# Decoder layer with a state-space scan: prologue order, weight passes of ScalarE, and the last two pairs of chunk 3

### What does this kernel compute?

```
# 1: selective scan; DI=512 channels, N=16 states, H=256
hs, gate = split(x @ Win.T); hs = silu(conv4(hs) + bconv)
dt_in, Bm, Cm = split(hs @ Wx.T); dt = softplus(dt_in @ Wdt.T + bdt)
h_t = exp(-exp(A_log) * dt_t) * h_{t-1} + dt_t * Bm_t * hs_t     # 512 x 16 states
y = (sum_n h_t[n] * Cm_t[n] + hs * D) * silu(gate)
x = layernorm(x + y @ Wout.T)
# 2: attention without tokens' own keys: G = softmax(q k^T) of ctx (256 x 256), q = ctx@Wq.T + bq, k = ctx@Wk.T + bk
x = layernorm(x + x @ G.T)
# 3: FFN with ternary weights (scale = 1/mean|W|, round, clip to -1..1) and 8-bit activations
x = layernorm(x + bitlinear(silu(bitlinear(x, W1)), W2))
```

### What does the change do?

- Prologue: the load of `ident` goes from fourth place to behind `wdt`; ScalarE does the first tap of chunk 1 ahead of the silu of chunk 0; the cast of `ident` on VectorE goes behind the taps; the copy of `bcT` goes from ScalarE to VectorE; each chunk's `dt` has its own bank and is read by itself.
- Weights: ScalarE's passes over w1 and w2 go in 2 pieces of 1,024 columns, where they went in 4 of 512; those of w1 come at slots 8, 9, 14 and 16, and the second half of w2 is scaled behind the loop. The bias of q and k is added on ScalarE, at slot 12, and no longer on VectorE.
- VectorE's products `u` of chunks 2 and 3 come at slots 4 and 5 (before 7 and 8), GpSimd's last input term at slot 25 (before 28), and GpSimd's small `wback` waits for the last scan.
- Last two pairs of chunk 3: GpSimd makes `Cg`, the last four rows of C times half the transposed gate, and the states of steps 30 and 31 are multiplied by that. Step 30 is added by TensorE to the bank of `zT3`; step 31 is summed on VectorE to `late` and goes into `acc` in products of its own. The gate of chunk 3 is applied to the first 14 states, ahead of the last scan.

```diff
-PE_AT = {"vG": STEPS + 1, "v": STEPS + 2, "gate": 3, "uT": {3: 1, 10: 2}, "qk": 8, "wsum1": 11, "energy": 12, "zT": {18: 0, 25: 1, 28: 2},
-         "wsum2": 15, "add_z": {21: 0, 27: 1, 30: 2}, "attT": 22, "wg": 31}
-ACT_AT = {"gate": 5, "uT": {4: 1, 11: 2}, "zT": {19: 0, 26: 1, 29: 2}, "ex": 17, "attT": 24,
-          "w2_abs": {9: 0, 10: 1, 12: 2, 13: 3}, "scale": ({15: 0, 16: 1, 18: 2, 20: 3}, {24: 0, 25: 1, 27: 2, 28: 3}),
-          "sign": ({17: 0, 19: 1, 21: 2, 22: 3}, {})}
-DVE_AT = {"u": {7: 2, 8: 3}, "w1_abs": {1: 3}, "g2": 6, "qk": 9, "w1_mean": 12, "energy": 13, "z": {12: 0, 20: 1, 27: 2},
-          "ssum": 17, "w2_mean": 16, "vT": STEPS - 1}
-POOL_LEAD = 3
-PIECES = 4
+PE_AT = {"gate": 3, "uT": {3: 1, 8: 2}, "wsum1": 6, "qk": 9, "energy": 13, "wsum2": 15, "zT": {18: 0, 25: 1, 28: 2}, "g2T": 20,
+         "add_z": {21: 0, 27: 1, 30: 2}, "attT": 23, "wg": 31, "vG": STEPS + 1, "v": STEPS + 2}
+ACT_AT = {"uT": {4: 1, 11: 2}, "gate": 5, "qk": 12, "ex": 17, "zT": {20: 0, 27: 1, 29: 2}, "g2T": 22, "attT": 25,
+          "w2_abs": {10: 0, 12: 1}, "scale": ({8: 0, 9: 1}, {23: 0}), "sign": {14: 0, 16: 1}}
+POOL_AT = {"ub": {4: 7, 12: 15, 20: 23, 25: 31}, "Cg": 23, "ssum": 18}
+DVE_AT = {"w1_abs": {1: 3}, "u": {4: 2, 5: 3}, "g2": 6, "w1_mean": 7, "energy": 14, "z": {12: 0, 20: 1, 27: 2, 31: 3},
+          "w2_mean": 16, "ssum": 17, "vT": STEPS - 1}
+ABS_PIECES = (4, 2)
+PIECES = 2
+LATE = 2
@@ loads
-            load("ident", ident[:, :], ident_d)
             load("win1", win[:, 1, :, :], win_d[:, 1, :, :])
             load("win2", win[:, 2, :, :], win_d[:, 2, :, :])
             load("wx", wx[:, :, :], wx_d)
             load("wbc", wbc[:, :, :], wbc_d)
             load("wdt", wdt[:, :], wdt_d)
+            load("ident", ident[:, :], ident_d)
@@ TensorE
+            def gate_transpose():
+                wait_free(pe, "g2T")
+                nc.tensor.transpose(bank("g2T")[:, 0:M], g2[:, DI - P:DI], ident[:, :]).then_inc(full("g2T"), 1)
+
+            def last_z_transpose():
+                pe.wait_ge(hc_ready, STEPS - LATE + 1)
+                wait_free(pe, f"zT{DC - 1}")
+                for j in range(2):
+                    nc.tensor.matmul(bank(f"zT{DC - 1}")[:, 0:P], ident[:, :], hc[:, (STEPS - LATE) % HC_RING, j, :],
+                                     start=(j == 0), stop=False, skip_group_check=True)
+                wait_read(pe, f"y{DC - 1}")
+                nc.tensor.matmul(bank(f"zT{DC - 1}")[:, 0:P], z[:, DC - 1, :], ident[:, :], is_transpose=True, start=False,
+                                 stop=True, skip_group_check=True).then_inc(full(f"zT{DC - 1}"), 1)
@@ acc_last_z
                 for a in (1, 0):
-                    nc.tensor.matmul(bank(f"acc{a}")[:, 0:H], zT[:, DC - 1, :], wout2[:, a, :], start=False, stop=True,
+                    nc.tensor.matmul(bank(f"acc{a}")[:, 0:H], zT[:, DC - 1, :], wout2[:, a, :], start=False, stop=False,
+                                     skip_group_check=True)
+                pe.wait_ge(late_ready, 1)
+                for a in (1, 0):
+                    nc.tensor.matmul(bank(f"acc{a}")[:, 0:H], late[:, :], wout2[:, a, :], start=False, stop=True,
                                      skip_group_check=True).then_inc(acc_ready, 1)
@@ TensorE's slots
-                if 0 <= s - LAG_Y < STEPS:
+                if 0 <= s - LAG_Y < STEPS - LATE:
                     sum_y(s - LAG_Y)
...
                 if s == PE_AT["v"]:
+                    last_z_transpose()
                     acc_v()
...
-            z_transpose(DC - 1)
             acc_last_z()
@@ ScalarE
+            def read_qk():
+                wait_full(act, "qk")
+                nc.scalar.activation(qk[:, 0, :], bank("qk")[:, 0:H], ACT.Identity, bias=vec[:, V_BQ:V_BQ + 1])
+                nc.scalar.activation(qk[:, 1, :], bank("qk")[:, H:2 * H], ACT.Identity,
+                                     bias=vec[:, V_BK:V_BK + 1]).then_inc(read("qk"), 1)
+            def read_gT():
+                wait_full(act, "g2T")
+                nc.scalar.mul(g2T[:, :], bank("g2T")[:, 0:M], 0.5).then_inc(read("g2T"), 1)
...
             read_proj3()
+            first_tap(1)
             silu(0)
-            first_tap(1)
             first_tap(2)
...
-            softplus(0)
-            read_bcT()
-            softplus(1)
-            softplus(2)
+            for c in range(DC):
+                softplus(c)
...
-            read_z(DC - 1)
+            read_last_z()
             nc.scalar.preload_act_table_set("silu_and_others")
+            scale_weights(1, 1)
             for i in range(PIECES):
                 sign_weights(1, i)
@@ GpSimd
+                if step == STEPS - LATE:
+                    pool.wait_ge(Cg_ready, 1)
+                    factor = Cg[:, 0:2, :]
+                else:
+                    factor = Cb[:, n:n + 2, :]
...
+            def gated_rows():
+                wait_read(pool, "g2T")
+                nc.gpsimd.tensor_tensor(Cg[:, :, :], Cb[:, N - 2 * LATE:N, :],
+                                        g2T[:, :].unsqueeze(1).to_broadcast([P, 2 * LATE, M]), ALU.mult).then_inc(Cg_ready, 1)
@@ step_of_w1
+                pool.wait_ge(h_ready, STEPS)
                 pool.wait_ge(winv_ready, 1)
@@ VectorE: last_apply_c
-                nc.vector.tensor_tensor(hc[:, (STEPS - 1) % HC_RING, :, :], h[:, (STEPS - 1) % H_RING, :, M:T], Cb[:, n:n + 2, :],
+                dve.wait_ge(Cg_ready, 1)
+                slot = (STEPS - 1) % HC_RING
+                nc.vector.tensor_tensor(hc[:, slot, :, :], h[:, (STEPS - 1) % H_RING, :, M:T], Cg[:, 2:4, :],
                                         ALU.mult).then_inc(last_hc_ready, 1)
+                dve.wait_ge(last_hc_ready, 1)
+                nc.vector.tensor_tensor(late[:, :], hc[:, slot, 0, :], hc[:, slot, 1, :], ALU.add).then_inc(late_ready, 1)
@@ VectorE's order
-            dve.wait_ge(ld["ident"], 16)
-            nc.vector.tensor_copy(identb[:, :], ident[:, :])
             earlier_taps(0)
             earlier_taps(1)
             earlier_taps(2)
+            dve.wait_ge(ld["ident"], 16)
+            nc.vector.tensor_copy(identb[:, :], ident[:, :])
             read_xdt()
             read_bc()
             first_B_diagonals(0)
+            read_bcT()
             dt_times_hs(0)
...
-                if s == DVE_AT["qk"]:
-                    read_qk()
...
-            apply_gate(DC - 1)
             second_norm()
```

More of the change, by code:

```diff
@@ L66 @@
     ["bc", "y0", "y2", "acc0"],
-    ["dt0", "gate", "energy", "vT", "acc1"],
-    ["dt2", "uT1", "qk", "wsum1", "wsum2", "zT0", "attT", "zT1", "zT2", "wg", "zT3", "qT", "down"],
+    ["dt0", "dt3", "gate", "energy", "vT", "acc1"],
+    ["dt2", "uT1", "wsum1", "qk", "wsum2", "zT0", "g2T", "attT", "zT1", "zT2", "wg", "zT3", "qT", "down"],
 ]
@@ L71 @@
 TURN = {name: turn for names in BANK_USES for turn, name in enumerate(names)}
-DT_PARTS = [(0, 1), (1, 2), (2, 4)]
+UT_PARTS = [(0, 1), (1, 2), (2, 4)]
 ORDER = (0, 1, 3, 2)
@@ L82 @@
 SLOTS = range(0, STEPS + LAG_Y)
-PE_AT = {"vG": STEPS + 1, "v": STEPS + 2, "gate": 3, "uT": {3: 1, 10: 2}, "qk": 8, "wsum1": 11, "energy": 12, "zT": {18: 0, 25: 1, 28: 2},
-         "wsum2": 15, "add_z": {21: 0, 27: 1, 30: 2}, "attT": 22, "wg": 31}
-ACT_AT = {"gate": 5, "uT": {4: 1, 11: 2}, "zT": {19: 0, 26: 1, 29: 2}, "ex": 17, "attT": 24,
-          "w2_abs": {9: 0, 10: 1, 12: 2, 13: 3}, "scale": ({15: 0, 16: 1, 18: 2, 20: 3}, {24: 0, 25: 1, 27: 2, 28: 3}),
-          "sign": ({17: 0, 19: 1, 21: 2, 22: 3}, {})}
-POOL_AT = {"ssum": 18}
-DVE_AT = {"u": {7: 2, 8: 3}, "w1_abs": {1: 3}, "g2": 6, "qk": 9, "w1_mean": 12, "energy": 13, "z": {12: 0, 20: 1, 27: 2},
-          "ssum": 17, "w2_mean": 16, "vT": STEPS - 1}
-POOL_LEAD = 3
+PE_AT = {"gate": 3, "uT": {3: 1, 8: 2}, "wsum1": 6, "qk": 9, "energy": 13, "wsum2": 15, "zT": {18: 0, 25: 1, 28: 2}, "g2T": 20,
[5 more added lines that the diff above has]
+          "w2_mean": 16, "ssum": 17, "vT": STEPS - 1}
 LOW_PAIRS = 1
 HIGH_PAIRS = 7
-PIECES = 4
+ABS_PIECES = (4, 2)
+PIECES = 2
+LATE = 2
 WARM_UP = 8
@@ L170, in decoder_layer @@
         z = sb("z", [P, DC, P])
+        g2T = sb("g2T", [P, M])
+        Cg = sb("Cg", [P, 4, M])
+        late = sb("late", [P, M])
         zT = sb("zT", [P, DC, M])
-        wsum = sb("wsum", [P, 2 * PIECES])
+        wsum = sb("wsum", [P, sum(ABS_PIECES)])
         wmean = sb("wmean", [P, 2])
@@ L221, in decoder_layer @@
         u_ready = [sem(f"u{c}_ready") for c in range(DC)]
-        last_hc_ready = sem("last_hc_ready")
+        last_hc_ready, g2T_ready, Cg_ready = sem("last_hc_ready"), sem("g2T_ready"), sem("Cg_ready")
+        late_ready = sem("late_ready")
         gtanh_ready, nmax_ready, diag_srec_ready = sem("gtanh_ready"), sem("nmax_ready"), sem("diag_srec_ready")
@@ L262, in wait_dt, with piece @@
         def wait_dt(eng, c):
-            wait_read(eng, f"dt{min(c, 2)}")
-        def piece(tile, i):
-            size = tile.shape[1] // PIECES
+            wait_read(eng, f"dt{c}")
```

(95 more changed lines are left out.)

### Where does the old version spend its time?

How to read it: one execution, slowest core, us unless ns; L and a number is a source line. 1 busy time by engine, 2 the same in 40 slices (tenths; PEclk the granted TensorE clock), 3 DMA queues, 4 the chain that set the end, 5 groups by cost and what they waited for, 6 DMA issues and landing times.

```text
span 81.2 us, 1231 instructions; the slowest of 8 cores (78.3 to 81.2 us)
## 1 busy us (share of the span) xinstructions
PE 70.2 (86%) x387; PEld 55.6 (69%) x387; DVE 61.7 (76%) x101; ACT 59.2 (73%) x128; POOL 45.0 (56%) x69
## 2 busy tenths in 40 slices
PE   4999499979998949999999999999999779698700
PEld 4977299858766828899898899988897454243400
DVE  1003584597899999999999999999999629649370
ACT  4247646579999909699999999999992089363630
POOL 3010896049958799646949589996698304000000
PEclk9999999999999999999999999999999999999999
DMA  1767999300999992000000000000000000000001
GB/s 5 237 179 143 297 304 326 145 9 0 88 290 274 379 384 85 0 4 0 0 0 4 8 0 0 0 0 0 0 0 0 0 8 0 0 0 0 0 0 65
DMA packets 3210, 6.56 MB, mean 81 GB/s; under 512 B 498, under 2 KB 1924, under 8 KB 2948
## 3 DMA queue, kind: packets, MB, share of 16 engines
q1 hardware_dynamic: 3060, 6.35, 27.0%
q10 hardware_dynamic: 144, 0.13, 0.5%
HBM read 6.34 MB, written 0.14 MB: 80 GB/s over the span
## 4 chain that ended last, share of the span: by engine, by line
ACT 33%; DMA 21%; PE 17%; DVE 15%; issue 5%; SPq 4%; POOL 2%; DVEq 0%; ACTq 0%
ACT decay L734 17%; DMA Bb<-b_rows 11%; DMA win<-in_win 8%; DVE h L1050 4%; ACT w2f L712 3%; ACT w1q L721 3%; SPq L279 3%; ACT w1f L712 2%; PE bank L351 2%; PE bank L463 2%; PE bank L361 2%; DMA c_rows<-bc_rows 2%; PE bank L483 2%; DVE hmax L1101 2%; POOL ub L883 2%
## 5 line engine op out<-in xcount | busy, mean ns | idle before, releaser
L1050 DVE TENSOR_TENSOR_SCAN h<-decay,bank 128x512 f32<-128x512 f32 x28 | 32.5, 1202 | 0.9 <-PE bank L463 0.7
L895 POOL TENSOR_TENSOR hc<-h,Cb 128x256 f32<-128x256 f32 x31 | 25.2, 826 | 7.8 <-DVE h L1050 6.6
L463 PE MATMUL bank<-diag_B,uT 128*128 128x256 f32 x112 | 28.6, 382 | 0.5 <-DVE uT L1016 0.5
L734 ACT ACTIVATE decay<-dt,negA 128x255 f32<-128x255 f32 x64 | 27.8, 501 | 0.0
L463 PEld LDWEIGHTS bank<-diag_B,uT 128*128 128x128 f32 x112 | 19.5, 190 | 2.5 <-DVE uT L1016 0.8
L483 PE MATMUL bank<-ident,hc 128*128 128x128 f32 x64 | 12.1, 277 | 1.7 <-POOL hc L895 1.5
L483 PEld LDWEIGHTS bank<-ident,hc 128*128 128x128 f32 x64 | 8.3, 141 | 4.8 <-POOL hc L895 2.3
L869 POOL TENSOR_TENSOR diag_B<-ident,bc 128x512 f32<-128x512 f32 x6 | 6.2, 1056 | 3.8 <-DVE diag_B L994 3.8
L492 PE MATMUL bank<-w1q,identb 128*128 128x512 bf16 x27 | 6.2, 379 | 0.0
L1050 DVE TENSOR_TENSOR_SCAN h<-decay,ub 128x512 f32<-128x512 f32 x4 | 5.9, 1482 | 0.0
L333 PE MATMUL bank<-xT,win 128*128 128x256 f32 x16 | 4.8, 450 | 1.2 <-DMA win<-in_win 1.1
(11 more groups left out here) (136 smaller groups left out, 110.7 us busy)
## 6 DMA issues: line engine op xcount, KB each, us to landing
w1f<-in_w SPq DMA_DIRECT2D x1, 1024.0 KB, 10.0
w2f<-in_w SPq DMA_DIRECT2D x1, 1024.0 KB, 11.1
Cb<-c_rows SPq DMA_DIRECT2D x1, 768.0 KB, 7.6
wing<-in_wing SPq DMA_DIRECT2D x1, 512.0 KB, 10.8
win<-in_win SPq DMA_DIRECT2D x3, 128.0 KB, 5.0
woutT<-in_woutT SPq DMA_DIRECT2D x1, 384.0 KB, 9.9
xT<-in_xT SPq DMA_DIRECT2D x1, 256.0 KB, 4.0
wx<-in_wx SPq DMA_DIRECT2D x1, 256.0 KB, 7.0
```

The costliest lines, as they stand in the source:

```text
L463: mm = nc.tensor.matmul(inputs(step).rearrange("p (j t) -> p j t", j=2)[:, :, half * M:(half + 1) * M], uT[:, c, half, :], diag_B[:, half, ...
L734: a = nc.scalar.activation(decay[:, step % DECAY_RING, j, 1:T], dt[:, c, 1:T], ACT.Exp, scale=negA[:, i:i + 1])
L895: nc.gpsimd.tensor_tensor(hc[:, step % HC_RING, :, :], h[:, step % H_RING, :, M:T], Cb[:, n:n + 2, :], ALU.mult).then_inc(hc_ready, 1)
L1050: nc.vector.tensor_tensor_scan(h[:, step % H_RING, :, :].rearrange("p j t -> p (j t)"), decay[:, step % DECAY_RING, :, :].rearrange("p j t ...
```

### What were the times without the change?

| | us |
|---|---|
| three runs | 83.11, 90.37, 81.77; median 83.11 |
| profiled execution, its time | 82.95 |
| its span on the slowest core (cores 78.3 to 81.2) | 81.2 |
| busy PE / DVE / ACT / POOL | 70.2 / 61.7 / 59.2 / 45.0 |

### Did it help?

The kernel now needs 1.4% more time.

The changed kernel took 83.64 us (median of 4, 83.37 to 83.96). The kernel before, with the runs beside it, has a median of 82.81 us. The ratio is 1.014, with a 95% interval of 1.0095 to 1.0185: slower by 1.4%. Medians are of all runs of a kernel, while ratios leave out runs in which one die ran slower than the other.

The account below looks back on a forecast made before the run. VectorE was taken to bound the loop, with ScalarE full beside it from 40 us and one dependent chain behind the last scan; gains of 0.7, 1.05 and 1.5 us sum to 3.25 from some 82.7, 2.9 kept: 79.9 us, range 78.3 to 81.7.

Parts of the forecast that it names:

- a gain of 0.7 us in the prologue: Before the first scan: 0.5 us from earlier taps of chunks 1 and 2, and a 0.25 us copy dropped from ScalarE.
- a gain of 1.05 us in the loop: Loop: passes over q and k 0.85, chunk 3's gate 0.3, shorter waits 0.4, last scan may lose 0.1.
- VectorE loses two passes: Loop: VectorE no longer makes the two passes over q and k, about 0.85 us net.
- gets lighter by about 2 us: Loop, ScalarE: longer pieces and half of w2's scaling moved behind the loop, less the bias of q and k.
- short waits of VectorE near the end: Loop, near its end: VectorE's waits for decays end as ScalarE gets lighter, estimated at 0.4 us.
- the end, a gain of 1.5 us less 0.3 for the gate of chunk 3: Last product with C to statistics: 2.80 us becomes 1.3; the 0.3 us gate was counted as VectorE's gain in the loop.
- the scaling of w2 behind the loop: Tail: ScalarE's moved scaling of w2 ends before ScalarE is wanted, so the rest is unchanged.
- The way to the other side: New waits for B, transposed gate, Cg, ident starve scans: 2 us in loop, one in prologue; 84.5 us; slower 0.04.
- a gain of 3.25: Whole kernel: the sum of the prologue, loop and tail gains, from some 82.7 us.
- the 2.9 that were kept: Whole kernel: 2.9 of 3.25 us kept, as C and B may not land sooner and could eat prologue gain.
- possible for 0.1 us: End of the loop: with wback moved away, the last scan, 1.65 us, may lose 0.1 us.

### Why was the prediction wrong?

The forecast was 79.9 us, from a gain of 0.7 us in the prologue, 1.05 in the loop and 1.5 behind the last scan. The kernel came out at 83.64, slower than before by 1.4%.

**The main cause: ScalarE's two scaling passes over w1, of 1.14 us each, were put behind a wait for VectorE and ahead of the decays that VectorE needs next.** ScalarE works in order. At slot 8 it waited 2.98 us for the weight mean, which VectorE makes at its own slot 7. That cut ScalarE's lead to the decays of steps up to 8, and then 2.1 us of scaling, counted from start to start, stood among those of steps 9 to 13. VectorE waited 2.2 us for decays (0.30, 0.61 and 1.30). The signs of w1, also earlier, held up the exponential of the attention, and VectorE with it, by 0.56 us more. With only the w1 passes moved back to slots 15 to 21 the kernel took 81.47 us, 1.6% faster than before (ratio 0.984, 0.9751 to 0.9925), and steps 7 to 15 took 10.10 us on the median core, where they took 12.39. With only the signs moved back they still took 12.38, and steps 15 to 23 fell from 10.26 to 9.54. So by the trace about 2.3 us come from the scaling and 0.7 from the signs. Some 0.3 of that was lost again later in the loop.

**Step that failed, first: a gain of 1.05 us in the loop, since VectorE loses two passes and ScalarE "gets lighter by about 2 us", which would end short waits of VectorE near the end.** The load did fall, though less: ScalarE's busy time went from 59.2 to 58.0 us. But the sum priced how much ScalarE does and never where. The slots were in the diff: what is at slot 8 needs a value that VectorE makes at slot 7, so when ScalarE comes out of that wait it is one step ahead at most, with the whole pile of the next slots to do. ScalarE waited in the kernel before as well, 1.91 us for w2, and went on at almost the same moment (30.49 against 30.63). What hurt is that more stood behind the wait. Against the kernel with the w1 passes moved back, where ScalarE waited too and went on at 30.30, it was 2.1 us of scaling and 1.6 us of decays, those of steps 9 and 10. Set against the start of step 7's scan, step 13's decays came 3.6 us later. From the first scan to the start of the last the medians are 40.90 us before and 43.84 after: a loss of 2.94 instead of a gain of about 1. Of it 1.2 us is the new end of chunk 3, told below.

The part of this term that was well priced is seen once the waits are gone. With the w1 passes moved back, steps 7 to 15 took 1.65 us less than before on the median core (10.10 against 11.75): two biases of q and k, 0.84, and one product `u`, 0.8, which only moved. The short waits near the end did go too: from step 23 to the last scan the cores took 9.53 to 9.89 us before and 9.53 to 9.55 in the changed kernel with the old end put back.

The long pieces themselves save time. A pass of 1,024 columns takes 1.14 us and one of 512 took 0.72, or 0.61 in a row of them. The Trainium skill, ScalarE: Activation LUTs, section "What ACT_TABLE_LOAD costs", gives 280 ns and 0.833 ns for each column for an instruction with one such pointer operand, with 93 ns of overlap between neighbours; worked out for 1,024 columns that is an estimate of 1.13 us, and the trace agrees with its 1.13 to 1.15 us.

**Second step that failed: the end, a gain of 1.5 us less 0.3 for the gate of chunk 3.** From the product with C to the statistics it came to 1.94 us where 1.3 was forecast. The sum followed VectorE's way alone: product, addition, half a product. TensorE was late: its four passes over the gated chunk began only at 65.67 and ended at 66.77, and those over `late`, the added products of step 31, came only behind them, though `late` had been ready at 66.05. Chunk 3's gate, its transpose and ScalarE's copy stand one behind the other there. The gated chunk was ready at 64.13 and was transposed at 64.95, as TensorE first did a product for the attention (63.64 to 64.67) and those of step 30; with those behind it, which no run tried, the chain might have come near the forecast. Ahead of the last scan the gate cost not 0.3 but 0.9 us, since it waited 0.62 for TensorE's sum of step 29. From step 23 to the last scan's start the new end made 10.76 us of 9.54, and from there to the statistics it saved 1.30 (1.25 + 1.94 against 1.69 + 2.80). So it gave back 1.2 of 1.3: with the end put back as before the kernel took 83.44 us, no slower. The 1.2 are the 0.9 for the gate and its wait, a wait of 0.19 for TensorE's input term ahead of step 29's scan, and 0.1 of smaller gaps. TensorE's wait for the bank of the transposed gate, 0.9 us on the slowest core, is no part of it. It was 0.2 to 0.9 on the eight cores, and step 23 to the last scan took 10.75 to 10.77 on all of them; with only the signs of w1 moved back it was gone and they took 10.75 to 10.89.

**What held: the prologue.** Forecast 0.7 us, 0.5 from the taps and 0.25 from a copy taken off ScalarE, and the first scan started 0.74 sooner on the median core. The taps ended 0.73 sooner there (11.97 against 12.70). From their end to the first softplus it then took 0.31 longer, and from there to the first decay 0.37 less. In that last stretch the copy is gone and each `dt` has its own bank; no run tells the two apart. So the total came out right though its terms did not: both gains were larger, and a loss between them was not foreseen. That is in part luck. On the slowest cores the gain was 0.50, all of it behind the taps: the taps ended no sooner (13.14 against 13.11), since TensorE could start on chunk 1's weights only at 8.43. Also as forecast, the scaling of w2 behind the loop ended before ScalarE was wanted.

**The way to the other side that was named was the wrong one.** It put the running dry of the scans down to B, the gate, Cg and ident. The scans did run dry in the loop, by a little more than the 2 us named, but for ScalarE's decays; the gate has 0.62 us of wait beside that, and the prologue lost nothing. The sums don't close either. The 3 us of that way, taken from a gain of 3.25, would end near 82.5 us and not at the 84.5 named; and 82.7 less the 2.9 that were kept is 79.8.

The sum as it came, by medians of the eight cores: −0.74 to the first scan, +2.94 in the loop, −0.44 in the last scan, −0.86 behind it, so +0.90 us.

### What carries over to other kernels?

When passes are moved between the slots of an engine that works in order, first look at which slot of which other engine each of them waits for. A pass that needs a value of slot 7 and is put at slot 8 takes the engine's lead away, though the ring of buffers is twelve steps deep here: the decays of the next steps, which could have been done in the time of the wait, stand behind it, and everything comes late by the length of what was put in. Put such work where the engine has lead to spend, and price a change by the first time at which each output is wanted, not by the busy time that it saves. And where a sum is cut short at its end, follow every operand of the last product: the one that wasn't shortened sets the new time.

### What did the runs show of the hardware?

The last scan, with both inputs in SBUF, took 1.65 us where it began during a GpSimd multiplication, and 1.22 us where it began behind it. In the kernel before, GpSimd's product of step 30 ran from 61.75 to 62.47 and the scan from 61.90 to 63.55; after the change the product had ended at 63.71 and the scan began at 64.05. It works the other way round as well: GpSimd's small operation `wback` began during the scan before and ended with it, at 63.54, after 0.98 us; behind the scan it took 0.42. GpSimd in the kernel before:

```profile
61.75 0.72 POOL L895 TENSOR_TENSOR hc<-h,Cb 128x256 f32<-128x256 f32 x1 [0.24 <-DVE h L1050]
...
62.56 0.98 POOL L907 TENSOR_SCALAR wback<-wmean 128x1 f32<-128x1 f32 x1
```

So `wback` was not what made the scan long, as the forecast had thought possible for 0.1 us: with the end of chunk 3 put back as before and `wback` still behind the scan, the scan took 1.65. The Trainium skill, SBUF — State Buffer, section "SBUF: two separate sides", says that a VectorE operation with two SBUF inputs and a GpSimd operation that reads SBUF lock a common pair of ports, so that the later one is held until the first is through; the trace agrees in kind, with 0.43 us lost where 0.57 us of the multiplication were left. A third of the 1.30 us that the new end saved from the last scan on came from this, which the forecast did not count: the scan began later, behind the gate and its wait, when the product was through.
